# Edge sums of a graph layer: from four exact float32 products per slot to two float32r products against one one-hot

## The diff under test

The messages of a slot are split into two float32r tensors, high (the relu, rounded when ACT writes it) and low (the rest, by DVE), both made for a pair of slots in one instruction of 1024 columns. The one-hot, float32r too, becomes the stationary operand and the messages the moving one, so a slot takes two products of 512 columns and the sums lie untransposed. ACT makes the one-hots, four slots at a time (four `Abs`, one `Relu` of 500 columns). PE runs LAG = 6 slots behind with the sums. (1 + eps) h is added by DVE when it reads the sums, and PE then turns the result with transposes that ACT copies out. The edge buffers are freed by pairs of slots; their number stays 12.

```diff
-                for t in range(PR - 1):
+                def edge_sums(t):
+                    n = USED * layer + t
+                    off = pe.value_load(b.slot_off[0:1, t:t + 1], min_val=0, max_val=(T - 1) * D)
+                    pe.wait_ge(s["hot_ready"], hot_groups * layer + t // RG + 1)
+                    pe.wait_ge(s["high_ready"], PAIRS * layer + t // 2 + 1)
+                    one_hot = hot[(hot_groups * layer + t // RG) % HR][:, t % RG, :]
+                    at = D * (t % 2)
+                    nc.tensor.matmul(sums[:, bass.ds(off, D)], one_hot, high[(PAIRS * layer + t // 2) % LR][:, at:at + D],
+                                     start=False, stop=False, skip_group_check=True)
+                    pe.wait_ge(s["low_ready"], PAIRS * layer + t // 2 + 1)
+                    nc.tensor.matmul(sums[:, bass.ds(off, D)], one_hot, low_pairs[t % GR // 2][:, at:at + D], start=False,
+                                     stop=False, skip_group_check=True).then_inc(s["sum_mm"], 1)
+
+                for t in range(PR):
                     edge_product(layer, t)
...
+                for t in range(PR, USED + LAG):
+                    if t < USED:
+                        edge_product(layer, t)
+                    if t >= LAG:
+                        edge_sums(t - LAG)
                 for t in range(T):
-                    pe.wait_ge(s["h_ready"], T * layer + t + 1)
-                    for k in range(KD):
-                        nc.tensor.matmul(sums[:, t * D + k * 128:t * D + k * 128 + R], b.H[0:R, t, k * 128:(k + 1) * 128],
-                                         eps_eye[layer], start=False, stop=False, skip_group_check=True)
...
+                for t in range(T - 1):
+                    sums_turned(layer, t)
                 for t in range(3):
                     wait_columns(pe, layer, t)
                 for m in range(KD):
-                    first(layer, m, m, GA, 0)
+                    first(layer, m, (3, 4, 5, 2)[m], GA, 0)
+                    if m == 0:
+                        sums_turned(layer, T - 1)
...
-                    nc.scalar.activation(edges[n % GR], edges[n % GR], ACT.Relu).then_inc(s["relu_ready"], 1)
+                for i in range(PAIRS):
+                    act.wait_ge(s["pre_ready"], USED * layer + min(2 * i + 2, USED))
+                    pair_summed(act, layer, i, LR)
+                    nc.scalar.activation(high[(PAIRS * layer + i) % LR][:, 0:width(i)], edge_pairs[i % (GR // 2)][:, 0:width(i)],
+                                         ACT.Relu).then_inc(s["high_ready"], 1)
+                    for t in (2 * i, 2 * i + 1):
+                        if t // RG + 1 < hot_groups:
+                            distance(layer, t // RG + 1, t % RG)
+                            if t % RG == RG - 1:
+                                one_hots(layer, t // RG + 1)
...
+            def low_part(layer, q):
+                dve.wait_ge(s["high_ready"], PAIRS * layer + q + 1)
+                v.scalar_tensor_tensor(low_pairs[q % (GR // 2)][:, 0:width(q)], edge_pairs[q % (GR // 2)][:, 0:width(q)], 0.0,
+                                       high[(PAIRS * layer + q) % LR][:, 0:width(q)], ALU.max, ALU.subtract)\
+                    .then_inc(s["low_ready"], 1)
...
-                    v.tensor_scalar(hot[n % HR], b.iota[:, 0:R], b.slot_dst[:, t:t + 1], None, ALU.is_equal)\
-                        .then_inc(s["hot_ready"], 1)
                     dve.wait_ge(s["edge_mm"], n + 1)
...
+                    if t % 2 and t > 1:
+                        low_part(layer, t // 2 - 1)
...
+                for t in range(T):
                     dve.wait_ge(s["closed"], T * layer + t + 1)
-                    v.tensor_copy(b.XT[:, :, t * R:(t + 1) * R], tile_sums(t)).then_inc(s["xt_dve"], 1)
+                    dve.wait_ge(s["h_ready"], T * layer + t + 1)
+                    v.scalar_tensor_tensor(b.V[0:R, t, :], b.H[0:R, t, :], b.g1_eps[0:R, layer:layer + 1],
+                                           b.ps[0:R, 3 + t, :], ALU.mult, ALU.add).then_inc(s["g_ready"], 1)
```

More of the change, by code:

```diff
@@ L15 @@
 F16 = mybir.dt.float16
+F32R = mybir.dt.float32r
 I32 = mybir.dt.int32
@@ L1007, in l1_gnn_block @@
     pf = b.P[:, :, :].rearrange("p t n -> p (t n)")
-    hot = [pf[:, 128 * u:128 * u + R] for u in range(HR)]
-    eps_eye = [pf[0:R, 1024 + 128 * i:1024 + 128 * i + R] for i in range(NL)]
-    zeros_f32 = pf[0:1, 1408:1664]
+    hot = [b.hot_r[:, u, 0:RG * R].rearrange("p (a n) -> p a n", a=RG) for u in range(HR)]
+    near = [pf[:, 1536 + 512 * u:1536 + 512 * u + RG * R].rearrange("p (a n) -> p a n", a=RG) for u in range(2)]
+    zeros_f32 = pf[0:1, 2560:2816]
+    edge_pairs = [x[:, :, :].rearrange("p k n -> p (k n)")[:, 1024 * u:1024 * (u + 1)] for x in (b.QT, b.KT, b.XT)
+                  for u in range(2)]
+    low_pairs = [x[:, 1024 * u:1024 * (u + 1)] for x in b.low_r for u in range(2)]
+    high = b.high_r
+    hot_groups = NSLOT // RG
     zeros = zeros_f32.bitcast(BF16)
@@ L1038, in wait_columns @@
     def wait_columns(engine, layer, t):
[L1040 to L1043, removed]
+        engine.wait_ge(s["xt_act"], T * layer + t + 1)
     with nc.Block(no_gpsimd_drain=True) as block:
@@ L1074, in _ @@
                     rows_stored(layer)
[L1075 removed]
+                sp.wait_ge(s["high_ready"], PAIRS * layer + GR // 2)
                 if layer == 0:
@@ L1158, in first, with sums_turned @@
                             lambda k: b.XT[:, k, lo:hi], KD).then_inc(s["m1_mm"], 1)
+            def sums_turned(layer, t):
+                pe.wait_ge(s["g_ready"], T * layer + t + 1)
+                if t >= 3:
+                    wait_columns(pe, layer, t - 3)
+                for k in range(KD):
+                    last = nc.tensor.transpose(b.ps[:, t % 3, k * R:(k + 1) * R], b.V[0:R, t, k * 128:(k + 1) * 128],
+                                               b.ident[0:R, 0:R])
+                last.then_inc(s["gt_mm"], 1)
             def second(layer, t):
@@ L1303, in _ @@
                     second(layer, t)
-                for m, bank in enumerate((4, 5, 0, 1)):
+                for m, bank in enumerate((0, 1, 4, 5)):
                     first(layer, m, bank, GB, 1)
@@ L1449, in _ @@
                             .then_inc(s["embedded"], 1)
-                for t in range(0, T, 2):
-                    act.wait_ge(s["closed"], T * layer + t + 1)
-                    nc.scalar.activation(b.XT[:, :, t * R:(t + 1) * R], tile_sums(t), ACT.Copy).then_inc(s["xt_act"], 1)
+                for t in range(T):
+                    act.wait_ge(s["gt_mm"], T * layer + t + 1)
+                    nc.scalar.activation(b.XT[:, :, t * R:(t + 1) * R], turned_sums(t), ACT.Copy).then_inc(s["xt_act"], 1)
                 for m in range(KD):
-                    hidden_out(layer, m, m, GA, 0)
+                    hidden_out(layer, m, (3, 4, 5, 2)[m], GA, 0)
                 for t in range(3):
```

99 lines of the change are left out of this document (59 added, 40 removed).

## The computation

```python
h = x                                        # 625 nodes x 512
for l in range(3):
    e = relu(h[src] + edge_attr @ We[l] + be[l])      # 10000 edges x 512
    agg = segment_sum(e, dst, num_segments=n)         # summed by target node
    g = (1.0 + eps[l]) * h + agg
    g = relu(relu(g @ W1[l] + b1[l]) @ W2[l] + b2[l])
    h = layernorm(g) * gamma[l] + beta[l]
return h @ Wf + bf
```

## Baseline

| | |
|---|---|
| runs | 2461.62 us median of 3 (2460.31 to 2463.12) |
| profiled execution | span 2460.5 us |
| PE busy | 2277.9 us, 93% |
| DVE, ACT, POOL busy | 1105.7, 700.9, 616.0 us |
| the three edge stages | from 363 to 515, 557 to 709 and 752 to 907 us of the span |

### One profiled run, no edit

The page is one execution under the profiler, slowest core; times in us unless marked ns, Lnnn a source line. Parts: engine busy times, 40 slices in busy tenths (PEclk is TensorE's granted clock), DMA queues, the critical chain, the costliest instruction groups (busy, mean ns, idle before and its releaser), DMA issues. The chain is left out here.

```text
span 2460.5 us, 35289 instructions
## 1 busy us (share of the span) xinstructions
PE 2277.9 (93%) x12133; PEld 1471.8 (60%) x12133; DVE 1105.7 (45%) x2643; ACT 700.9 (28%) x1366; POOL 616.0 (25%) x625
## 2 busy tenths in 40 slices
PE   5798969999999999999999999999997896989998
PEld 4475547766766765566566576576653333567775
DVE  8733885545545546735325325335442223530102
ACT  0422333323333323225225135135201111112111
POOL 0463666506515520010100100101123442111110
PEclk9898989999999998999999999999989997979999
DMA  3122027517516533010110110110037646458885
GB/s 91 49 68 78 1 64 222 151 31 225 152 43 212 152 100 113 1 61 38 51 68 1 58 60 1 57 52 1 21 141 246 230 169 208 108 217 320 306 298 181
DMA packets 70260, 285.73 MB, mean 116 GB/s; under 512 B 19274, under 2 KB 19402, under 8 KB 62158
## 3 DMA queue, kind: packets, MB, share of 16 engines
q1 hardware_dynamic: 35771, 189.60, 22.0%
q0 software_dynamic: 32448, 91.31, 12.3%
q10 hardware_dynamic: 1872, 2.56, 0.4%
HBM read 407.54 MB, written 26.23 MB: 176 GB/s over the span
## 5 line engine op out<-in xcount | busy, mean ns | idle before, releaser
L86 PE MATMUL ps<-XT,W 128*128 128x250 f32 (+1 forms) x1200 | 335.4, 435 | 3.5 <-ACT XT L1420 1.6
L86 PEld LDWEIGHTS ps<-XT,W 128*128 128x128 f32 x1200 | 229.0, 193 | 106.4 <-issue 22.3
L1150 PE MATMUL ps<-XN,W 128*128 128x512 f32 x498 | 256.8, 598 | 2.6 <-ACT GT L1472 2.6
L1856 POOL TENSOR_TENSOR H<-H,RB 125x512 f32<-125x512 f32 x40 | 50.5, 1266 | 723.9 <-DVE XN L2179 611.6
L86 PE MATMUL ps<-W,HT 128*128 128x512 f32 (+1 forms) x312 | 141.5, 608 | 0.8 <-ACT HT L3293 0.5
L86 PEld LDWEIGHTS ps<-HT,W 128*128 128x128 f32 x1088 | 126.3, 195 | 8.8 <-issue 7.7
L86 PE MATMUL ps<-HT,W 128*128 128x128 f32 x1088 | 126.6, 278 | 0.8 <-DVE HT L3304 0.8
L2567 POOL DMA_INDIRECT result_rows<-KT,LOGC x61 | 61.9, 1016 | 257.0 <-DVE KT L3324 211.7
L1126 POOL DMA_INDIRECT XT<-node_rows,LOGC x81 | 77.3, 954 | 173.8 <-DMA node_rows<-V 122.2
L1288 PEld LDWEIGHTS ps<-P,QT 128*128 128x128 f32 x672 | 89.2, 194 | 44.5 <-issue 44.5
L1288 PEld LDWEIGHTS ps<-P,KT 128*128 128x128 f32 x672 | 88.1, 192 | 39.7 <-issue 39.7
(11 more groups left out here) (654 smaller groups left out, 4422.7 us busy)
## 6 DMA issues: line engine op xcount, KB each, us to landing
W<-in_L_ffn_Wgud SPq DMA_DIRECT2D x103, 896.0 KB
W<-in_L_ffn_w SPq DMA_DIRECT2D x36, 2048.0 KB, 7.9
W<-in_L_gnn_Wqkv SPq DMA_DIRECT2D x4, 3072.0 KB, 10.0
W<-in_L_gnn_W SPq DMA_DIRECT2D x5, 2048.0 KB, 14.4
H<-in_L_ffn_Wgud SPq DMA_DIRECT2D x11, 896.0 KB
XN<-in_L_ffn_Wgud SPq DMA_DIRECT2D x11, 896.0 KB
V<-in_L_ffn_Wgud SPq DMA_DIRECT2D x11, 896.0 KB
P<-in_L_ffn_Wgud SPq DMA_DIRECT2D x11, 896.0 KB
```

The lines of the kernel that those rows point to most:

```text
L86: last = nc.tensor.matmul(out, lhs(k), rhs(k), start=(k == 0), stop=(k == nk - 1))
L1150: nc.tensor.matmul(b.ps[:, n % PR, :], b.EAT[:, t * 128:(t + 1) * 128], We[layer], start=True, stop=True)\
L1856: ins = nc.gpsimd.tensor_tensor(b.H[0:R, t, :], b.H[0:R, t, :], b.RB[0:R, at:at + D], ALU.add)
```

## Expected

PE, busy 93%, was taken as the bound. Stage savings of 34.5, 35.5 and 38.3 less 4.8 give 103.5, less 22.0 at the loads 81.5: 2460.5 becomes 2379.0, forecast 2380 us; own range 2366 to 2400, outer 2350 to 2430.

## Measured

New time over old: 0.9758, so faster.

The changed kernel takes 2400.24 us, median of four runs (2396.89 to 2407.46), beside 2460.97 (2458.21 to 2463.12) for the kernel before on the same chip: ratio 0.9758, 95% interval 0.9741 to 0.9776. It is faster by 60.7 us. The profiled execution has a span of 2395.2 us, 65.3 less than before.

What follows compares the result with a forecast made beforehand.

Steps and rivals of the forecast that it cites:

- PE's slot: PE in mid-stage: edge product 0.87 plus two float32r products of 0.22, 1.31 us a slot, 0.44 less.
- Rival 4: PE's sums: float32r is not one pass; two passes give 2465 us (chance 0.05), four give 2682 (0.04).
- rival 2: Mid-stage handovers between PE, DVE and ACT: 1.45 us a slot, 35 us more, 2415; chance 0.17.
- Other engines: Per pair of slots: DVE 2.42 us, ACT 2.0, POOL 2.50, all behind PE's 2.62.
- third rival: DVE's low part holds POOL's gathers for its full 1.2 us: 1.85 a slot, 134 us more, 2514; chance 0.07.
- The hole at the load: Bias rows and W1, W2 load beside gathers, delaying PE once per layer: 6.8 + 7.8 + 7.4 = 22.0 us.
- Rival 1: At the load of bias rows and W1, W2, the stall is absorbed: 22 us less, 2358; chance 0.17.
- G to the first sums: Start of each layer: first sums at first gather G + 9.2 us, 4.1 later than before.
- first to 77th sums: Middle of each stage: the 77th sums start 76 x 1.31 = 99.6 us after the first, without the load's delay.
- 77th sums to the closing: Stage end: PE waits for the last low parts; last product 3.0 us behind, closing from G + 108.8 to G + 112.2.
- DVE's blocked part: Third layer: one DVE instruction again takes 5.97 us instead of 0.28, so 4.8 us stay.
- closing to W1: End of each stage: DVE's bank reads and the transposes put W1 3.75 + 0.45 us behind the closing, before 1.64.

Runs made afterwards that it cites:

- f7: Changed kernel without VectorE's low part; TensorE makes its second product from the high part again: 2376.15 us, ratio 0.9655 to the kernel before.
- f4: Changed kernel without VectorE's low part and without TensorE's product with it, so sums take the high part alone: 2371.19 us, ratio 0.9636 to the kernel before.
- second profile: The changed kernel itself, unedited, run and profiled again beside the first three experiments: 2399.87 us, ratio 0.9752 to the kernel before.
- f1: Changed kernel with second- and third-layer loads of W1, W2 and three of four bias rows cut to 8 columns: 2386.78 us, ratio 0.9718 to the kernel before.
- f5: The kernel before, with the loads of the second and third layer cut to 8 columns: 2460.42 us, ratio 0.9999 to the kernel before uncut.
- e2: Changed kernel plus unused edge products on PE before the first sums, three in the first layer, eight in the others: 2400.38 us, ratio 0.9743 to the kernel before.
- e3: Changed kernel with the second layer's ten small DVE angle steps done before its first add: 2400.58 us, ratio 0.975 to the kernel before.
- f3: Changed kernel without TensorE's product with the low part; VectorE still makes it and TensorE waits for it: 2408.44 us, ratio 0.9795 to the kernel before.
- f6: Changed kernel with W1, W2 loads between stages, bias rows spread, angle steps and POOL's additions moved, three unused first-layer products: 2388.80 us, ratio 0.9704 to the kernel before.

## Afterwards

### Why the prediction was right, and where 20 us went

**PE's slot: right.** 1.32 us beside 1.31; one record per float32r product and 0.23 us behind the low one. Rival 4, two or four passes, is out, and so in mid-stage is rival 2, handovers at 1.45.

**Other engines: durations right, the conclusion not.** Add 0.68, low part 1.22 (forecast 1.28 less overlap), ACT's relu 1.06 (1.05). The 1.31 a slot held. Wrong was that POOL would be 0.06 a slot ahead of it, at 2.50 a pair: it takes 2.64.

**The low part beside gathers.** This was my third rival, and its mechanism is there, at 0.14 us a pair instead of the 1.2 feared. In the timeline a gather that starts before a low part takes 0.95; one that starts further inside it ends 0.82 us behind its end. (Begun 0.01 us behind the low part, seven gathers of eight take 0.95 and the low part 1.26; the eighth takes 2.02.) In three cases of the changed kernel, the low part has 0.27, 0.80 and 1.07 us to go when the gather starts, and the gather takes 1.09, 1.62 and 1.90. It is no matter of three cases: all 94 gathers of that profile that began 0.06 to 1.08 us into a low part end 0.81 to 0.83 behind it. One of the longest:

```profile
404.18 1.21 DVE L1753 SCALAR_TENSOR_TENSOR low_XT<-XT,high 128x1024 fp32r<-128x1024 f32 x1
404.32 1.90 POOL L1146 DMA_INDIRECT KT<-node_rows,LOGC  x1 [0.30 <-issue]
```

The earlier trace rows already held this price: the DVE instruction there ends at 623.27 and the gather at 624.09, 0.82 later. I had noted that the gather took 0.16 us more, and not that 0.82 of it were still to do when the instruction ended.

So the two do settle in step, as I argued against this rival, but not at a free phase. Were POOL ahead by x us, its second gather would start x us earlier in the low part, with x more of it to go, and would end no sooner. This follows from the 0.82; f7 and f4 agree with it, in that their gathers, with no low parts beside them, stay at 0.95 and POOL gets ahead in f7. (The two over 1.0 in each began inside one of the angle steps and end 0.82 behind it.) In mid-stage, with PE at the same 1.32, it costs nothing by itself.

(The Trainium skill, SBUF — State Buffer, section Who interferes with whom, says that whichever instruction starts first holds the shared port for its whole length and the other fully blocks. DVE's 6.67 us beside POOL's additions and the held gathers agree. A gather that started first does not: low parts that began 0.03 to 0.94 us behind one took 1.21 to 1.23, their time when alone, so here the gather holds up nothing of them for its 0.95 us.)

**The hole at the load: right in place, cause and size**, 23.0 us beside 22.0 (4.1, 9.3, 9.6 beside 6.8, 7.8, 7.4). In the second profile it is 25.9 (7.2, 10.5, 8.2). f1 and f5 show the cause, for the second and third layer. Rival 1, that it is absorbed, is out. My reason against it, a lead of only 1 us, holds, and there is a second one that I had missed.

Take the time from the start of a gather to the start of its add. In slots 8 to 14, ahead of the load, it is 6.0 to 10.9 us before, but 3.6 to 4.6 in the changed kernel and in f7, where a gather alone takes some 3.7 to land: f7 gets ahead only later, so it doesn't test a lead at the load. And in mid-stage, with POOL waiting for PE, it is 16.4 us before and 5.9 in f7, while the slowest gather beside each load takes 9 to 12. So even a full lead would fall short here: of the 12 buffers, whose number the change left as it was, about half now wait for sums that run six slots behind the products, where they ran two behind. That more buffers or a smaller lag would close the holes is not tested.

**The stage lengths: too short by 21.9 us** (398.9 beside the 377.0 that 116.4, 117.4, the holes and the 4.8 make). By terms, first gather G to W1:

| term, three layers | forecast | measured | difference | second profile |
|---|---|---|---|---|
| G to the first sums | 28.6 | 30.5 | +1.9 | 31.1 |
| first to 77th sums, holes in it | 320.8 | 329.1 | +8.3 | 332.4 |
| 77th sums to the closing, DVE's blocked part in it | 15.0 | 24.5 | +9.5 | 24.7 |
| closing to W1 | 12.6 | 14.8 | +2.2 | 12.0 |

Of the first, 1.3 are the first layer's start at half clock (e2). Of the second, 3.8 are the angle steps of the second layer, which I had read past: DVE spends 2.42 us a pair, and another 0.80 doesn't fit (e3 removes the pauses); 2.7 are 1.32 beside 1.31, 1.0 the holes. The third is the largest, and nearly the same in both profiles (24.5 and 24.7); it is the end of a stage. I had put the last product 3.0 us behind the start of the 77th sums, with the last low parts as the bound; in the first layer it starts 5.3 behind (478.02 to 483.30), and the sums follow one another at 0.87 to 0.90:

```profile
481.20 0.49 PE L1299 MATMUL ps<-high,hot_r 128*125 128x512 f32 x1 [0.16 <-issue]
482.07 0.49 PE L1299 MATMUL ps<-high,hot_r 128*125 128x512 f32 x1
482.97 0.49 PE L1299 MATMUL ps<-high,hot_r 128*125 128x512 f32 x1 [0.17 <-issue]
483.62 1.29 PE L1322 MATMUL ps<-P 1*125 1x512 bf16 x5
484.98 3.42 PE L1185 MATMUL ps<-ident,V 125*128 125x125 f32 x16
484.00:488.30 4.30, 4.23 (x21) 3.31 (x19) 3.38 (x5) 1.77 (x3) 0.00 (x0) 0.63 0.00 0
```

```profile
L1294 PEldq TENSOR_LOAD <-LOGC x249: 294/301/321, 370.3 to 840.9; - x125
L1294 PEldq FUSED_REGOPS  x249: 151/151/165, 370.6 to 841.3; - x125
L1294 PEldq SEQ_ASSERT  x249: 18/18/24, 370.9 to 841.5; - x125
```

The register of each slot costs the sequencer records of 0.30 + 0.15 + 0.02 = 0.47 us, not only the 0.30 of the earlier trace rows. With its two waits and the gaps between all these, the loads of two slots start at least 0.87 us apart, in the changed kernel and in f3, f4 and f7. This pace doesn't depend on PE's work: f4, with one product of 0.22 a slot instead of 0.44, ends its stages mostly at 0.87 to 0.91 too. And f7, whose sequencer was ahead of PE when the edge products ended, starts its sums 0.47 apart as long as that lasts, and then 0.87. Two of the last sums of f4, then the last four high products of f7's first layer:

```profile
472.08 0.49 PE L1299 MATMUL ps<-high,hot_r 128*125 128x512 f32 x1 [0.46 <-ACT high L1493]
472.97 0.49 PE L1299 MATMUL ps<-high,hot_r 128*125 128x512 f32 x1 [0.39 <-issue]
```

```profile
478.82 0.40 PE L1299 MATMUL ps<-high,hot_r 128*125 128x512 f32 x1
479.29 0.40 PE L1299 MATMUL ps<-high,hot_r 128*125 128x512 f32 x1
479.82 0.49 PE L1299 MATMUL ps<-high,hot_r 128*125 128x512 f32 x1
480.69 0.49 PE L1299 MATMUL ps<-high,hot_r 128*125 128x512 f32 x1
```

Beside an edge product the 0.87 is covered by the 1.32 of a slot; where the edge products have ended nothing covers it. How much of it is the register and how much the waits, no run shows: none took the register away. f7 splits the term: without low parts the 77th sums to the closing take 12.9 us where I had 10.2 without DVE's blocked part, so 2.7 of the 9.5 are there without them, and 6.8 belong to the wait for the last low parts and to the blocked one. The fourth term is the transposes at a mean clock of 0.63 in the first layer (window above); in the second profile each layer takes 4.0 from the closing to W1, and the term is gone.

The forecast's 81.5 less the 21.9 is, but for rounding, the 59.5 that the stages gave. Outside them the span is 5.8 us shorter, 65.3 in all. I know no cause of that. In the second profile of the changed kernel it is 4.0, and in those of e2 and f4, with the same code there, 0; so it is luck that it takes from the miss. The medians lie 0.5 us above the span before and 5.0 after, where I had reckoned with 1.1; that leaves the 60.7 measured. The miss of 20.2 us is thus 21.9 of stages, less 5.8, plus 3.9 for the distance from span to median, and rounding. The likeliest case was the right one; its own range, 2366 to 2400, was missed by 0.2 us, and the outer range held.

### What to carry to other kernels

When the fullest engine is relieved, compute the pace of the next one with the new work running beside it, not from its rows of before: here a DVE instruction of two SBUF inputs held the gathers that began 0.06 us or more inside it until 0.82 us behind its own end. A row of before that shows such an overlap is to be read for where the held instruction ends, not only for how much longer it took. A lead of 5% is no lead, and what a slow engine used to hide (a 3 MB load, extra steps on DVE, a register load) has to be priced again: one run that cuts the suspect in both kernels, as f1 and f5, settles it. Count too for how long a buffer is held: a larger lag between product and sum took from the gathers the head start that the buffers had given them. Where engines run at equal paces the gains of single fixes don't add (f6). And look at how a stage ends: the handovers that mid-stage hides stand bare there, and 9.5 of the 21.9 us were lost in it.

### What I had not expected of the hardware

- A gather started 0.06 us or more inside a two-input DVE instruction ends 0.82 us behind it, whatever was left of that (0.14 to 1.16 us, 94 gathers); one started first stays at 0.95.
- Removing a product from a PE that was busy 60.0 of 60.0 us left the kernel no faster, and 8.6 us slower by the medians (f3).
- PE's granted clock fell to 0.50 to 0.63 behind waits of a few us, and the same work took 6.25 us instead of 3.67.
- Reading one register for a matmul's address took records of 0.47 us on the sequencer, in three steps, and with the waits of a slot the sequencer came round no faster than every 0.87 us, with 0.22 or 0.44 us of products in the slot.
